# Expert layers of a macaron block: gating on raw rows, normalising the gathered rows, and storing the table by quarters

**Profiler page.** The page is one execution under the profiler, slowest core; times in us unless marked ns, Lnnn a source line. Parts: engine busy times, 40 slices in busy tenths (PEclk is TensorE's granted clock), DMA queues, the critical chain, the costliest instruction groups (busy, mean ns, idle before and its releaser), DMA issues. The chain is left out here.

```text
span 2768.9 us, 102913 instructions
## 1 busy us (share of the span) xinstructions
PE 2421.5 (87%) x45278; PEld 1874.3 (68%) x45278; DVE 1628.3 (59%) x3404; ACT 1709.3 (62%) x2183; POOL 931.8 (34%) x1507
## 2 busy tenths in 40 slices
PE   7288655788999999999999999999999999973886
PEld 4255422566787878887787888778788888742554
DVE  7733189788776776666766656767742111177431
ACT  6222134657778787778778777877777777662221
POOL 1178701223222224422222442222243222111787
PEclk9599966899999999999999999999999999985998
DMA  7545411211212112212112221211121111162554
GB/s 243 170 94 104 72 43 31 71 54 56 63 58 63 48 58 64 71 56 67 55 56 66 71 64 59 64 59 58 59 77 58 49 44 50 53 233 55 102 104 72
DMA packets 185103, 207.18 MB, mean 75 GB/s; under 512 B 35984, under 2 KB 151712, under 8 KB 184480
## 3 DMA queue, kind: packets, MB, share of 16 engines
q1 hardware_dynamic: 158880, 165.60, 19.3%
q0 software_dynamic: 24576, 34.10, 7.6%
q10 hardware_dynamic: 1152, 0.26, 0.0%
HBM read 131.68 MB, written 76.02 MB: 75 GB/s over the span
## 5 line engine op out<-in xcount | busy, mean ns | idle before, releaser
L1820 PEld LDWEIGHTS at_mix<-at_val,at_ew 128*64 128x64 f32 x34816 | 1211.4, 137 | 191.5 <-issue 19.0
L1335 ACT ACTIVATE at_ew<-at_ring 128x1024 f32<-128x1024 f32 (+1 forms) x1280 | 1125.3, 898 | 325.7 <-PE at_ring L1802 318.4
L1820 PE MATMUL at_mix<-at_val,at_ew 128*64 128x68 f32 x34816 | 1248.5, 223 | 1.2 <-DVE at_mixed L1624 0.6
L1802 PE MATMUL at_ring<-at_qT,at_kT 98*64 98x512 bf16 (+3 forms) x5120 | 693.4, 351 | 28.5 <-ACT at_ew L1335 19.3
L1256 POOL TENSOR_SCALAR_AFFINE_SELECT at_ew<-at_ew 128x256 f32<-128x256 f32 x512 | 249.8, 490 | 1021.7 <-ACT at_ew L1335 1019.8
L1624 DVE TENSOR_TENSOR at_mixed<-at_mix,at_prob 128x272 f32<-128x272 f32 x256 | 112.3, 439 | 479.9 <-PE at_mix L1820 478.3
L1802 PEld LDWEIGHTS at_ring<-at_qT,at_kT 98*64 98x64 bf16 x5120 | 223.9, 111 | 87.0 <-ACT at_ew L1335 34.9
L1278 POOL TENSOR_TENSOR at_val<-at_vo,at_val 128x256 f32<-128x256 f32 x384 | 274.7, 736 | 7.5
L356 POOL DMA_INDIRECT out_dram<-ffn_xn,ffn_idx_all x128 | 208.4, 1628 | 53.3 <-issue 35.6
L1885 PE MATMUL at_side<-at_w_all,at_turned 128*64 128x512 f32 (+1 forms) x1024 | 203.5, 543 | 20.4 <-ACT at_turned L1351 16.3
L346 POOL DMA_INDIRECT ffn_xn<-table,ffn_idx_all x128 | 125.1, 977 | 270.6 <-DMA ffn_idx_all<-ffn_idx_hi 232.2
(11 more groups left out here) (249 smaller groups left out, 2706.2 us busy)
## 6 DMA issues: line engine op xcount, KB each, us to landing
table<-ffn_xn SPq DMA_DIRECT2D x32, 512.0 KB, 6.6
q_parts<-at_parts SPq DMA_DIRECT2D x64, 192.0 KB, 2.6
k_parts<-at_parts SPq DMA_DIRECT2D x64, 192.0 KB, 2.9
at_qT<-q_parts SPq DMA_DIRECT2D x128, 96.0 KB
at_kT<-k_parts SPq DMA_DIRECT2D x64, 192.0 KB
ffn_front<-in_L_attn_x_dram SPq DMA_DIRECT2D x16, 512.0 KB, 5.7
ffn_w_in<-in_L_ffn_w_dram SPq DMA_DIRECT2D x32, 256.0 KB
at_xin<-out_dram SPq DMA_DIRECT2D x32, 256.0 KB, 6.5
```

Of the source, the lines that this page charges most:

```text
L1335: act.activation(ew[u % NE_BUF][:, a:b], ring[u % 2][:, a:b], ACT.Exp).then_inc(s["exp_ready"], 1)
L1802: lastm = pe.matmul(ring[u % 2][h:h + HALF, at:at + (CH - t) * P], kT[q][:, kc + j * P + h:kc + j * P + h + HALF], qT[q][:, qc + t * P:qc ...
L1820: m = pe.matmul(mix[block_of[u] % 2][h:h + HALF, t * K * VW:(t + 1) * K * VW], ew[u % NE_BUF][:, col + h:col + h + HALF], val[q][:, tile0 ...
```

**Old kernel.**

| what | value |
|---|---|
| median of 3 executions | 2761.82 us |
| span of the profiled execution (its own time) | 2768.9 us |
| front and softmax of the first layer, about 0 to 75 us | PE busy 50.00 of the first 50 us, DVE 40.35, ACT 41.02, granted clock 1.00 |
| search of the first layer, 75 to 110 us | DVE busy 27.02 of 35 us, PE 4.38, granted clock 0.52, DMA share 0.93 |
| expert loop of the first layer, 125 to 345 us | POOL busy 166.44 of 220 us, PE 169.77, DVE 71.81, granted clock 0.90 |
| second layer, front from 2420 to 2490 us | PE busy 52.99 of 70 us, DVE 50.84, ACT 47.20 |
| second layer, expert loop, 2550 to 2769 us | POOL busy 167.01 of 219 us, PE 166.67, DVE 71.43 |
| first indirect gather | 125.65 us in the first layer, 2550.09 us in the second |

**Computes.**

```python
def _layernorm(x, axis=-1, eps=1e-05):
    m = jnp.mean(x, axis=axis, keepdims=True)
    v = jnp.var(x, axis=axis, keepdims=True)
    return (x - m) / jnp.sqrt(v + eps)

def _L0_ffn_ref(x, gate_w, w1, w2):            # 8192 rows of 256, 8 experts, 256 hidden
    xf = x.reshape(N, D)
    probs = jax.nn.softmax(xf @ gate_w.T, axis=-1)
    scores_sel = _xmoe_route(probs)            # threshold 0.9, then the best N/8 rows of each expert
    h = jax.nn.gelu(jnp.einsum('nd,efd->enf', xf, w1), approximate=False)
    y_e = jnp.einsum('enf,edf->end', h, w2)
    return jnp.einsum('ne,end->nd', scores_sel, y_e).reshape(B, T, D)

x = x + 0.5 * _L0_ffn_ref(_layernorm(x), gate_w, w1, w2)
x = x + _L0_attn_ref(_layernorm(x), Wq, Wk, Wv, Wr, Wo)
x = x + 0.5 * _L0_ffn_ref(_layernorm(x), gate_w, w1, w2)
```

**Change tried.** Rows go straight from DRAM to their place in the tile `xn` and stay unnormalised. The gate has its mean over the 256 columns subtracted, so that the product with a raw row is the product with the centred row; the root (made by Ln, Exp and one Newton step on half of the rows at a time) multiplies the logits after their maximum is subtracted. In the gate product the transposed rows are now the loaded weights and the 8 gate columns the moving operand, 8 products for each group of 4 x 128 rows; the copy and the second transpose of the logits are gone. Mean and root are stored in two more columns of the table, and the gathered rows are normalised on VectorE, 128 rows at a time, before TensorE transposes them. Half of the softmax and comparison work is placed between the statistics of later groups. Rows are stored to the table, and in the first layer to the output, in four quarters on GpSimd's queue in place of SP's.

```diff
+    LOADS = (1, 1, 2, 2, 2, 2, 2, 2, 1, 1)
+    STORES = 4
...
             def _(sp):
-                for g in range(XB):
-                    load(g)
-                for g in range(G):
-                    sp.wait_ge(xn_act, g + 1)
-                    sp.wait_ge(xn_dve, g + 1)
-                    if g + XB < G:
-                        load(g + XB)
-                    if g < EARLY:
-                        store(g)
-                for g in range(EARLY, G):
-                    store(g)
+                for n, size in enumerate(LOADS):
+                    a = LOAD_OF.index(n) * GT
+                    b = a + size * GT
+                    sp.dma_start(words(xn, a * D, (b - a) * D, b - a), src_p[:, a:b, :]).then_inc(x_loaded[n], 16)
...
-                if residual:
-                    sp.dma_start(dst, src).then_inc(rows_stored, 16)
...
             def _(pool):
+                for n in range(STORES):
+                    for loaded in x_loaded[LOAD_OF[n * G // STORES]:LOAD_OF[(n + 1) * G // STORES - 1] + 1]:
+                        pool.wait_ge(loaded, 16)
+                    pool.dma_start(table_p[:, n * (T // STORES):(n + 1) * (T // STORES), 0:D], xS[n]).then_inc(rows_stored, 16)
+                if residual:
+                    for n in range(STORES):
+                        pool.dma_start(dst_p[:, n * (T // STORES):(n + 1) * (T // STORES), :], xS[n]).then_inc(rows_stored, 16)
...
             def _(act):
-                root(0)
                 for g in range(G):
-                    if g + 1 < G:
-                        root(g + 1)
-                    normalise(g)
-                    if g >= 1:
-                        turn(g - 1)
+                    turn(g)
+                    if g == GV:
+                        roots(0)
                     if g == GV + 2:
-                        copy_logits(0)
-                    if g == G - 2:
                         exponentials(0)
-                turn(G - 1)
-                copy_logits(1)
+                roots(1)
                 exponentials(1)
...
             def _(dve):
-                for g in range(2):
-                    statistics(g)
-                for g in range(G):
-                    scale(g)
-                    if g + 2 < G:
-                        statistics(g + 2)
...
+                def scales(v):
+                    ts = slice(v * TV, (v + 1) * TV)
+                    dve.wait_ge(act_stage, ROOTED[v])
+                    dve.wait_ge(dve_front, VAR_READY[v])
+                    ch(dve.tensor_tensor(newton[:, ts], root0[:, ts], root0[:, ts], ALU.mult))
+                    ch(dve.tensor_tensor(newton[:, ts], newton[:, ts], var[:, ts], ALU.mult))
+                    ch(dve.tensor_scalar(newton[:, ts], newton[:, ts], -0.5, 1.5, ALU.mult, ALU.add))
+                    ch(dve.tensor_tensor(rstd[:, ts], newton[:, ts], root0[:, ts], ALU.mult))
...
-                for v in range(2):
-                    softmax(v)
-                    compare(0, v)
-                    for o in range(NE):
-                        if o + 1 < NE:
-                            compare(o + 1, v)
-                        weigh(o, v)
...
+                AHEAD = {GV + 4: 1, GV + 5: 3, GV + 6: 4}
+                stepped = 0
+                for g in range(G):
+                    statistics(g)
+                    if g == GV - 1:
+                        variances(0)
+                    if g == GV:
+                        scales(0)
+                    if g == GV + 1:
+                        softmax(0)
+                    if g == GV + 3:
+                        dve.wait_ge(consts_ready, 2)
+                        probabilities(0)
+                    while stepped < AHEAD.get(g, 0):
+                        step(stepped, 0)
+                        stepped += 1
+                variances(1)
+                step(stepped, 0)
+                scales(1)
+                for o in range(stepped + 1, NE):
+                    step(o, 0)
+                softmax(1)
+                ch(dve.tensor_copy(score[:, :, NE], mv[:, :, 0]))
+                ch(dve.tensor_copy(score[:, :, NE + 1], rstd[:, :]))
+                probabilities(1)
+                for o in range(NE):
+                    step(o, 1)
...
                     for s in range(2):
                         dve.wait_ge(gathered[q][s], (e // 2 + 1) * 16 * J // 2)
-                        dve.tensor_scalar(slot_score[q][:, halves[s]], rows[q][:, halves[s], D + e], 0.5, None, ALU.mult
-                                          ).then_inc(slot_score_ready, 1)
-                        if s == 0 and e + 2 < NE:
-                            list_slots(e + 2)
+                        dve.tensor_scalar(slot_score[q][:, halves[s]], rows[q][:, halves[s], D + e], 0.5, None, ALU.mult)
+                        for j in range(s * J // 2, (s + 1) * J // 2):
+                            last = dve.tensor_scalar(rows[q][:, j, 0:D], rows[q][:, j, 0:D], rows[q][:, j, D + NE:D + NE + 1],
+                                                     rows[q][:, j, D + NE + 1:D + NE + 2], ALU.subtract, ALU.mult)
+                        last.then_inc(slot_score_ready, 1)
+                    if e + 2 < NE:
+                        list_slots(e + 2)
...
                 def logits(g):
-                    pe.wait_ge(xnT_ready, g + 1)
-                    at = ZW - g * NE
-                    for k in range(DK):
-                        last = pe.matmul(bank[0][:, :], gateZ[:, k, at:at + P], xnT[g % 2][:, k, :],
-                                         start=(g % GV == 0 and k == 0), stop=(g % GV == GV - 1 and k == DK - 1))
+                    pe.wait_ge(xT_ready, g + 1)
+                    for t in range(GT):
+                        at = (g % GV * GT + t) * NE
+                        for k in range(DK):
+                            last = pe.matmul(bank[g // GV][:, at:at + NE], xT[g % 2][:, k, t * P:(t + 1) * P], gateT[:, k, :],
+                                             start=(k == 0), stop=(k == DK - 1))
                     last.then_inc(logits_ps, 1)
...
                     def turn_rows(s):
-                        pe.wait_ge(gathered[q][s], (e // 2 + 1) * 16 * J // 2)
+                        pe.wait_ge(slot_score_ready, e * 2 + s + 1)
...
-    table = nc.dram_tensor("table", [N, D + w1.shape[0]], F32).ap()
+    table = nc.dram_tensor("table", [N, D + w1.shape[0] + 2], F32).ap()
```

More of the change, by code:

```diff
@@ L64, in build_ffn @@
     G = T // GT
[L65 to L68, removed]
+    LOADS = (1, 1, 2, 2, 2, 2, 2, 2, 1, 1)
+    LOAD_OF = [n for n, size in enumerate(LOADS) for _ in range(size)]
+    STORES = 4
+    SCORED = NE + 2
     LANES = P // NE
@@ L106, in build_ffn @@
         gate_in = sb("gate_in", [NE, D])
-        gateZ = sb("gateZ", [P, DK, ZW + NE + ZW])
-        front = sb("front", [P, XB * GT * D + 2 * DK * GT * P])
-        xn = sb("xn", [P, T * D])
[L111 to L117, removed]
+        gate_sum = sb("gate_sum", [NE, 1])
+        gate_mean = sb("gate_mean", [NE, 1])
+        gate_c = sb("gate_c", [NE, D])
+        gateT = sb("gateT", [P, DK, NE])
+        PK = SLOT_LO * T // 2
+        front = sb("front", [P, 6 * PK + 2 * DK * GT * P])
+        xn = sb("xn", [P, T * D])
+        stats = sb("stats", [P, T, 6])
+        mv = sb("mv", [P, T, 2])
+        var = sb("var", [P, T])
+        logv = sb("logv", [P, T])
+        root0 = sb("root0", [P, T])
+        newton = sb("newton", [P, T])
+        rstd = sb("rstd", [P, T])
         prob = sb("prob", [P, NE, T])
@@ L123, in build_ffn @@
         order = sb("order", [P, NE, T])
-        score = sb("score", [P, T, NE])
+        score = sb("score", [P, T, SCORED])
         row_t = sb("row_t", [P, T])
@@ L152, in pairs @@
             return tile[:, at:at + n].bitcast(BF16).rearrange("p (t d i) -> p t d i", t=T // 2, i=2)
-        PK = SLOT_LO * T // 2
         pick_hi = [pairs(front, 3 * q * PK, PK) for q in range(2)]
@@ L158, in build_ffn @@
         pick_t = [a[:, :, SLOT_LO:, :] for a in pick_lo]
-        xin = [words(front, b * GT * D, GT * D, GT) for b in range(XB)]
-        xnT = [words(front, XB * GT * D + q * DK * GT * P, DK * GT * P, DK) for q in range(2)]
-        xnG = [words(xn, g * GT * D, GT * D, GT) for g in range(G)]
+        xT = [words(front, 6 * PK + q * DK * GT * P, DK * GT * P, DK) for q in range(2)]
+        xG = [words(xn, g * GT * D, GT * D, GT) for g in range(G)]
+        xS = [words(xn, n * (T // STORES) * D, (T // STORES) * D, T // STORES) for n in range(STORES)]
         rows = [words(xn, q * J * ROW, J * ROW, J) for q in range(2)]
@@ L182, in build_ffn @@
         dve_stage = sem("dve_stage")
-        x_loaded = [sem(f"x_loaded{b}") for b in range(XB)]
-        GATE_TURNED, LOGITS_COPIED, EXPED = 1, (2, 4), (3, 5)
+        x_loaded = [sem(f"x_loaded{n}") for n in range(len(LOADS))]
+        GATE_TURNED, ROOTED, EXPED = 1, (3, 6), (4, 7)
+        GATE_READY, VAR_READY = 1, (2, 3)
         SHIFTED, ORDER_READY, SCORE_READY = (1, 2), 3, 4
```

(129 more changed lines are left out.)

**Predicted.** VectorE's work was taken to set the front, with TensorE almost abreast: some 12 us gained per layer, about 4 and 2 us given back in the expert loop, 5 to 6 kept; 2761.8 - 11 = 2751 us, between 2737 and 2766.

**Effect.** Change in run time: +2.3%.

The changed kernel takes 2826.07 us (median of 4 executions, 2823.53 to 2828.35) against 2761.78 us before; the ratio is 1.0231 (95% interval 1.0216 to 1.0245). It is slower by 64.3 us where 2751 us was forecast.

What follows compares the result with a forecast made beforehand.

Steps and rivals of the forecast that it cites:

- The step that failed: Front, TensorE: 16 weight loads per group cost about the same as the wide products or a little less, ending near 45 us.
- VectorE's path: Front: VectorE, freed of scaling, starts the softmax's second half near 50 us instead of 61.65, some 12 us earlier.
- The waits for TensorE and ScalarE's tables: Front: VectorE's waits for TensorE and for ScalarE's tables add perhaps 5 us before the softmax's second half.
- The expert loop: Expert loop, each layer: first expert's transposes about 4 us later for row normalisations, last scatter's wait about 2 us longer.
- a little queueing of key moves behind the stores: Each layer: key moves queue a little behind stores, no separate size; with it each layer keeps about 5 to 6 us.
- The strongest way to the other side: Quarter stores on GpSimd's queue end late or hold up loads, costing the front's gain: about 2774 us; slower had chance 0.16.

**Why the prediction was wrong.**

**The main cause.** The new gate product, with the gate's 8 columns as moving operand, left TensorE at its 1.2 GHz level through both fronts (granted clock 0.50 over 72 us of the second layer's front, with TensorE shown busy throughout). A group of 4 x 128 rows took 5.01 us of TensorE instead of 2.60 us, and the second half of the softmax started at 90.26 instead of 61.65 us: 28.6 us in the first layer and, counted from its first statistics, 27.5 us in the second (85.1 instead of 57.6 us), together 56 us of the 64.3 us by which the medians differ. This is shown from three sides: put alone into the kernel before, the product made it 2832.2 us; put back alone in the changed kernel, it left 2764.3 us; widened to 128 columns, of which 120 do nothing, it left 2759.4 us with the clock at 0.98.

**The step that failed** was "TensorE trades the wide products for 16 weight loads per group, which I put at about the same price as what they replace or a little less, ending near 45 us". The product took 3.27 us instead of 1.72 us and slowed its neighbours with it: the untouched transposes took 1.74 instead of 0.88 us, and TensorE ended the products at 85.7 us. The sum priced the instructions one by one at the speed of the kernel before and did not ask whether the clock would still be granted. At the higher level 16 loads with 128 columns behind them took 1.79 us a group, so the price itself was near; what 16 loads with 8 columns would cost at that level no run shows.

The Trainium skill (TensorE: Matmul & The Clock Gate, "What's actually happening") says that the throttled clock is the default state and that activity releases it. On the first point the traces agree: fronts begin at the lower level (in the run with 128 columns the first gate product took 3.04 us, the next ones 1.79 us). On the second they set a limit: with the 8-column products TensorE was shown as busy for 72 of 72 us, and the granted clock stayed at 0.50. The Trainium skill (the same page, "Seeing it yourself") also warns that the clock's events in a trace can be unreliable; here the first layer reads 1.00 while its transposes take the doubled 1.74 us.

**VectorE's path: 12 us a layer were forecast; 4.5 us were there in the first layer and 8.4 us in the second.** With the clock back, by 128 columns, the second half of the softmax started at 57.12 us and not near 50, against 61.65 us before; in the second layer, counted from the first statistics, it started after 49.2 us, against 57.6 us before:

```profile
2475.02 0.42 DVE L467 TENSOR_REDUCE ffn_row_t<-ffn_bank 128x32 f32<-128x256 f32 x1
```

The waits for TensorE and ScalarE's tables, put at 5 us, were mis-sized: VectorE waited 11.76 us for the first half's roots alone (8.36 us in the second layer), which stand on ScalarE behind the ninth group's copy and two table loads of 1.28 us. Placing the roots three groups earlier brought the start to 53.32 us in the first layer, but there VectorE then waited 12.34 us for the keys, against 3.48 us before; they landed 10 us after issue instead of 2 while the stores of rows to the output were under way. The forecast had "a little queueing of key moves behind the stores"; in that run it was 8.9 us, and it is the next wall in the first layer. That the stores delayed the keys is read from their overlap in the trace; no run took the stores away.

**The expert loop: about 6 us a layer were forecast as a loss, and the traces speak for 3.5 to 5 us.** The first half's transposes did slip, from 8.8 to 12.6 us after the first gather (2550.09 to 2558.87 us before, 2608.33 to 2620.89 us after). Set beside the profiled execution of the kernel before, the slip seems to cost nothing. But in that execution ScalarE waits, at the first expert of both layers, for something that the trace only calls remote (4.91 us in the first layer, 4.40 and 2.28 us in the second), a label that appears in no other run's trace; in the changed kernel it waits there for TensorE:

```profile
2570.20 0.60 ACT L446 ACTIVATE ffn_xn<-ffn_bank 128x512 f32<-128x512 f32 x1 [4.40 <-remote]
```

```profile
2630.12 0.60 ACT L425 ACTIVATE ffn_xn<-ffn_bank 128x512 f32<-128x512 f32 x1 [1.67 <-PE ffn_bank L803]
```

The kernel before with only the gate product exchanged has the same loop, line for line, and at the same three places ScalarE waits 0.28, 1.12 and 0.28 us. Its first gather and first scatter in the second layer:

```profile
2620.72 1.12 POOL L342 DMA_INDIRECT ffn_xn<-table,ffn_idx_all  x1 [150.88 <-DMA ffn_idx_all<-ffn_idx_hi]
...
2641.41 1.64 POOL L352 DMA_INDIRECT out_dram<-ffn_xn,ffn_idx_all  x1 [0.30 <-issue]
```

| from the first gather, us | to the first scatter, layers 1 and 2 | to the last scatter, layers 1 and 2 |
|---|---|---|
| kernel before, profiled execution | 23.7, 23.9 | 211.8, 210.2 |
| kernel before, only the gate product exchanged | 21.3, 20.7 | 205.6, 204.7 |
| changed kernel | 24.1, 24.5 | 209.1, 209.5 |
| changed kernel, gate product widened to 128 columns | 23.7, 23.9 | 207.8, 208.6 |

Against the second row the changed kernel's first scatter is 2.8 and 3.8 us later, and its last 3.5 and 4.8 us: this step of the forecast held roughly. With these 8 us the 56 us of the fronts come to the 64 us measured; as both are read from single executions, so close a fit is in part chance. What ScalarE waited for there, and whether other executions of the kernel before have these waits, stays open.

**The strongest way to the other side** was named as slow quarter stores, at 2774 us. The stores did not bring the loss: with all of them in place and only the gate product put back, the kernel took 2764.3 us. Nor would the rest of the change have been clearly faster: with the clock restored it stood within 0.15% of the kernel before in all three forms tried (the old gate product, 128 columns, and 128 columns with the roots earlier). With 128 columns the first gather came 3.4 us earlier in the first layer and 7.5 us in the second (counted from the first statistics), and the loops took 2.1 and 3.9 us more than in the kernel before with only the gate product exchanged: about 5 us net, where 11 were forecast, and the medians show 1.8 us, within the noise. So the 2759.4 us of that run lie inside the forecast's range without its sums having been right. At the lower clock the rest of the change did take off 6 us (2832.2 to 2826.1 us).

One caution on sizes: the profiled execution of the kernel before spans 7 us more than its median and that of the changed kernel is at its median, so the two spans differ by 57.5 us where the medians differ by 64.3 us.

**What to carry to other kernels.**

Before a wide moving operand is exchanged for a narrow one, price the stage at both clock levels of TensorE, and afterwards look at an operation that was not changed: if it has become slower too, as the transposes here (1.74 instead of 0.88 us), that points at the clock and not at the new instruction. A TensorE that is shown as busy throughout can still be at half speed. When a stage is shortened, look at which transfers were hidden behind its old length; here the stores to the output and the small moves of keys met once the front ended earlier. And before a stage is called free of cost, hold the profiled execution against the kernel's other times: here it was 7 us long, and a second kernel with the same loop gave another answer.

**What the runs showed of the hardware.**

- A stream of float32 weight loads of 128 columns with 8-column products, and eight 128-column transposes in each group, went with a granted clock of 0.50 for 72 us in which TensorE was shown busy without a gap; with 128-column products, loads and transposes unchanged, it was 0.98 over 40 us.
- At the lower level a load and an 8-column product followed the one before every 204 ns (3.27 us for 16); at the higher level a load and a 128-column product every 112 ns (1.79 us for 16).
- Eight moves of keys, 32 KB each, took 2.0 to 2.4 us to land on quiet queues and 9.3 to 10.9 us while 2 MB stores from another queue were in flight.
